# Zero products of two passes instead of one, one product made an addition, and GpSimd's weight folds behind the group norm's masked statistics

### Which function is being tuned?

```python
# linear attention, M = 16
Q, K, V = wq @ xf + bq, wk @ xf + bk, wv @ xf + bv
V = (max(xf) + mean(xf)) * V
Qf, Kf = softplus(Q).T, softplus(K)
KV = Kf @ V.T
norm = 1 / (Qf @ (sum(Kf) + 1e-6))
x = x + gamma * (Qf @ KV * norm)
# group norm of 32 groups, then attention of 8 heads of 16 channels
xn = (x - mean_group) * rsqrt(var_group + 1e-5) * gn_gamma + gn_beta
q, k, v = split(w_qkv @ xn + b_qkv)
x = x + w_proj @ (softmax(q.T @ k / 4) @ v) + b_proj
```

### What was edited?

The three `fill` groups ahead of the first projections become five products by `keep_clock`, of plain float32 zeros; the other groups go from 6, 2, 4, 8 and 14 float32r products to 4, 1, 4, 4 and 8 plain ones. GpSimd fills the float32 zeros (256 columns) first, in place of the float32r zeros (128 columns). The one-row product goes; its epsilon row is made for 16 partitions and added by VectorE as it takes the sum out of PSUM. GpSimd's folds wait for `gst_done`, the masked statistics of the group norm.

```diff
--- before.py
+++ after.py
@@ -101,8 +101,7 @@
         ones = sb("ones", [P, P])
         zeros = sb("zeros", [P, HID])
         eps_ln, eps_gn = sb("eps_ln", [P, 1]), sb("eps_gn", [P, 1])
-        eps_row = sb("eps_row", [1, C + 1])
-        zeros_r = sb("zeros_r", [P, P], F32R)
+        eps_row = sb("eps_row", [M0, C + 1])
         ident_r = sb("ident_r", [P, P], F32R)
 
         pick = sb("pick", [P, 4, H1, 4, D1], F32R)
@@ -328,11 +327,10 @@
         def _(pool):
             st = Steps(pool, pool_step)
 
-            pool.memset(zeros_r[:, :].bitcast(F32), 0.0).then_inc(zeros_ready, 1)
+            pool.memset(zeros[:, :], 0.0).then_inc(zeros_ready, 1)
             pool.memset(ones[:, :], 1.0)
             st.link(pool.memset(eps_row[:, :], 0.0))
             pool.memset(eps_row[:, C:C + 1], SUM_EPS).then_inc(consts_ready, 1)
-            pool.memset(zeros[:, :], 0.0).then_inc(zeros_ready, 1)
             pool.memset(eps_gn[:, :], GN_EPS)
             pool.memset(eps_ln[:, :], LN_EPS)
             pool.memset(v0[:, :, C:C + 1], 1.0)
@@ -357,6 +355,7 @@
                 pool.tensor_tensor(wfold[i][:, :, 1:C], wraw[i][:, :, 1:C],
                                    wraw[i][:, :, 0:1].to_broadcast([P, NH, C - 1]), ALU.subtract).then_inc(fold_done, 1)
 
+            pool.wait_ge(gst_done, 1)
             fold(2, "wv", B_ABV)
 
             st.link(pool.memset(mo[:, :, C:C + 1], 0.0))
@@ -391,23 +390,15 @@
                     pe.matmul(PS[:, bank, 0:P], zeros[:, 0:P], zeros[:, 0:P], start=True, stop=True)
 
 
-            def fill(n, bank):
-
-                for _ in range(n):
-                    pe.matmul(PS[:, bank, 0:P], zeros_r[:, :], zeros_r[:, :], start=True, stop=True)
-
 
             pe.wait_ge(zeros_ready, 1)
-            fill(3, GN_BANK)
-            pe.wait_ge(consts_ready, 1)
-            pe.matmul(PS[0:M0, KV_BANK, 0:C + 1], ones[0:1, 0:M0], eps_row[:, :], start=True, stop=False)
-            fill(6, GN_BANK)
+            keep_clock(5, GN_BANK)
             pe.wait_ge(loaded["a"], 16)
             for c in range(NCH):
                 i = pe.matmul(PS[:, ZV_BANK[c], 0:2 * M0 + C], x_in[:, P * c:P * c + P], in_a[:, A_Z:A_Z + 2 * M0 + C],
                               start=True, stop=True)
             i.then_inc(zv_ready, 1)
-            fill(6, GN_BANK)
+            keep_clock(4, GN_BANK)
 
             pe.wait_ge(loaded["b"], 16)
             pe.wait_ge(sp_done, 1)
@@ -417,25 +408,25 @@
             pe.wait_ge(consts_ready, 2)
             pe.wait_ge(v0_done, 1)
             for c in range(NCH):
-                i = pe.matmul(PS[0:M0, KV_BANK, 0:C + 1], sp_t[:, c, 0:M0], v0[:, c, :], start=False, stop=(c == NCH - 1))
+                i = pe.matmul(PS[0:M0, KV_BANK, 0:C + 1], sp_t[:, c, 0:M0], v0[:, c, :], start=(c == 0), stop=(c == NCH - 1))
             i.then_inc(kv_ready, 1)
-            fill(2, GN_BANK)
+            keep_clock(1, GN_BANK)
             pe.wait_ge(kvs_done, 1)
             pe.wait_ge(spq_done, 1)
             for c in range(NCH):
                 pe.matmul(PS[:, W0_BANK[c], 0:C + 1], spq[:, P * c:P * c + P], kvs[:, :], start=True, stop=True).then_inc(w0_ready, 1)
-            fill(4, GN_BANK)
+            keep_clock(4, GN_BANK)
 
             pe.wait_ge(w0_done, 2)
             for c in range(NCH):
                 i = pe.transpose(PS[:, W0T_BANK, P * c:P * c + P], w0_tok[:, c, :], ident)
             i.then_inc(w0t_ready, 1)
-            fill(8, W0_BANK[0])
+            keep_clock(4, W0_BANK[0])
 
 
             pe.wait_ge(gst_done, 1)
             pe.matmul(PS[:, GN_BANK, 0:G4 * NSTAT], gmat, gst[:, :, :].rearrange("p j s -> p (j s)"), start=True, stop=True).then_inc(gstat_ready, 1)
-            fill(14, W0_BANK[0])
+            keep_clock(8, W0_BANK[0])
 
 
             def fold_out(h):
@@ -1021,7 +1012,7 @@
             st.link(dve.scalar_tensor_tensor(gg[:, :], gsum[:, :], 1.0 / T, gmax[:, :], ALU.mult, ALU.add))
             st.link(dve.tensor_scalar(gg[:, :], gg[:, :], bcol(B_GAMMA), None, ALU.mult))
             dve.wait_ge(kv_ready, 1)
-            dve.tensor_copy(kvs[:, :], PS[0:M0, KV_BANK, 0:C + 1]).then_inc(kvs_done, 1)
+            dve.tensor_tensor(kvs[:, :], PS[0:M0, KV_BANK, 0:C + 1], eps_row[:, :], ALU.add).then_inc(kvs_done, 1)
 
             dve.wait_ge(w0_ready, 2)
             dve.reciprocal(rden[:, :], PS[:, W0_BANK[0]:W0_BANK[0] + 2, C]).then_inc(rden_done, 1)
```

### What does the profiler show before the change?

How to read it: one execution, slowest core, us unless ns; L and a number is a source line. 1 busy time by engine, 2 the same in 40 slices (tenths; PEclk the granted TensorE clock), 3 DMA queues, 4 the chain that set the end, 5 groups by cost and what they waited for, 6 DMA issues and landing times.

```text
span 98.9 us, 1914 instructions; the slowest of 8 cores (95.8 to 98.9 us)
## 1 busy us (share of the span) xinstructions
PE 93.1 (94%) x684; PEld 83.0 (84%) x684; DVE 58.8 (59%) x200; ACT 48.0 (49%) x116; POOL 24.2 (25%) x52
## 2 busy tenths in 40 slices
PE   5989999979999979989999999999999999999990
PEld 3957999669977669867899999899999999898880
DVE  4541452337376557367748424693869798698921
ACT  4031132322645424851657636923689787651740
POOL 7054559799996000000000000005000000000000
PEclk9999999999999999999999999999999999999999
DMA  2989999970000000000000000000000000000001
GB/s 48 193 271 291 287 337 361 330 259 7 7 0 0 0 0 10 3 0 0 0 0 7 0 0 0 0 0 7 0 0 0 0 0 10 0 0 0 0 0 53
DMA packets 2058, 6.14 MB, mean 62 GB/s; under 512 B 241, under 2 KB 1026, under 8 KB 1794
## 3 DMA queue, kind: packets, MB, share of 16 engines
q1 hardware_dynamic: 2048, 6.03, 20.0%
q10 hardware_dynamic: 2, 0.00, 0.0%
HBM read 5.90 MB, written 0.13 MB: 61 GB/s over the span
## 4 chain that ended last, share of the span: by engine, by line
PE 88%; DVE 6%; ACT 2%; issue 1%; POOL 0%; DVEq 0%; POOLq 0%
PE PS L397 9%; PE PS L673 8%; PE PS L391 5%; PE PS L453 4%; PE PS L755 4%; PE PS L746 4%; PE PS L767 3%; PE PS L489 3%; PE PS L467 3%; PE PS L502 2%; PE PS L444 2%; PE PS L657 2%; PE PS L758 2%; PE PS L658 2%; PE PS L662 2%; PE PS L732 2%
## 5 line engine op out<-in xcount | busy, mean ns | idle before, releaser
L397 PE MATMUL PS<-zeros_r 128*128 128x128 f32 x43 | 11.0, 425 | 1.0 <-POOL zeros_r L331 1.0
L397 PEld LDWEIGHTS PS<-zeros_r 128*128 128x128 f32 x43 | 9.9, 329 | 2.0 <-issue 1.1
L381 POOL TENSOR_TENSOR xs_hi<-xs,zeros 128x256 fp32r<-128x256 f32 x1 | 0.7, 729 | 35.7 <-DVE xs L1139 35.7
L391 PE MATMUL PS<-zeros 128*128 128x128 f32 x64 | 8.5, 275 | 0.0
L673 PE MATMUL PS<-w,hT 128*128 128x128 f32 x64 | 8.4, 278 | 0.0
L673 PEld LDWEIGHTS PS<-w,hT 128*128 128x128 f32 x64 | 7.7, 191 | 0.5 <-issue 0.5
L1224 DVE SCALAR_TENSOR_TENSOR tok<-PS,comb,tok 128x128 f32<-128x128 f32 x16 | 4.9, 346 | 5.3 <-PE PS L673 5.2
L938 ACT ACTIVATE hT<-PS,in_b 128x256 f32<-128x256 f32 x16 | 6.6, 470 | 3.0 <-PE PS L673 2.9
L391 PEld LDWEIGHTS PS<-zeros 128*128 128x128 f32 x64 | 7.9, 194 | 0.0
L962 ACT ACTIVATE p<-PS,mn 128x256 f32<-128x256 f32 x16 | 6.7, 473 | 1.1 <-DVE mn L1245 0.5
L1065 DVE TENSOR_REDUCE mx<-PS 128x2 fp32r<-128x512 f32 x8 | 5.1, 684 | 2.9 <-PE PS L467 2.9
(11 more groups left out here) (249 smaller groups left out, 231.1 us busy)
## 6 DMA issues: line engine op xcount, KB each, us to landing
w<-dram_w SPq DMA_DIRECT2D x2, 1024.0 KB, 13.5
wraw<-dram_wv SPq DMA_DIRECT2D x1, 576.0 KB, 6.7
woT<-dram_wo SPq DMA_DIRECT2D x1, 576.0 KB, 8.5
wraw<-dram_wq SPq DMA_DIRECT2D x1, 576.0 KB, 9.8
wraw<-dram_wk SPq DMA_DIRECT2D x1, 576.0 KB, 11.0
wf1raw<-dram_wf SPq DMA_DIRECT2D x1, 256.0 KB, 14.0
wf<-dram_wf SPq DMA_DIRECT2D x1, 256.0 KB, 14.2
in_b<-dram_b SPq DMA_DIRECT2D x1, 251.5 KB, 3.5
```

The source lines that it names most:

```text
L391: pe.matmul(PS[:, bank, 0:P], zeros[:, 0:P], zeros[:, 0:P], start=True, stop=True)
L397: pe.matmul(PS[:, bank, 0:P], zeros_r[:, :], zeros_r[:, :], start=True, stop=True)
```

### How fast was the old version?

| what | value |
|---|---|
| time, median of 2 runs | 100.63 us (100.42 to 100.85) |
| time of the profiled execution | 100.94 us |
| its span, slowest core (core 6) | 98.9 us |
| spans of cores 0, 2, 4, 7 | 95.8, 95.9, 96.2, 95.8 us |
| spans of cores 1, 3, 5 | 97.8, 97.5, 97.8 us |
| mean granted clock, of every core | 0.997 to 1.000 |
| TensorE busy on core 6 | 93.1 us (94%) |
| float32r zero products (L397) on core 6 | 43 products, 11.0 us |
| chain that ended last, share of TensorE | 88% |
| largest line of that chain | L397, 9% |

### What did the forecast say?

The prediction took the first 30 us to be bound by a chain of small steps on a TensorE at its lower speed. Its sum was 100.6 - 3.1 - 1.0 - 0.2 + 0.4 = 96.7 us, between 95.2 and 98.8.

### Did it help?

Run time went down by 5.0%.

The changed kernel takes 95.54 us (median of 11 runs) against 100.53 us for the kernel before (10 runs): a ratio of 0.9495, with a 95% interval of 0.946 to 0.953. It is 5.0 us faster. The ratio compares fast runs alone and leaves out two of the eleven, of 97.42 and 98.09 us, in each of which one core stands out (spans of 95.4 and 96.1 us). Its profiled execution took 95.35 us, and its slowest core has a span of 93.3 us where it had 98.9. The eight cores now lie between 92.3 and 93.3 us; before they lay between 95.8 and 98.9.

The account below looks back on a forecast made before the run.

Parts of the forecast that it names:

- the holes in the zero products: First 30 us: float32r zeros leave every second TensorE slot empty; closing them raises every core's clock between 6 and 16 us.
- The 3.1 us of lag of the slowest core: Up to the first values product: core 6 rises later than core 0; an early rise removes 3.1 us.
- The 1.0 us that all cores pay around the projections: Projections of xn: four passes shrink from 2.02 to about 1.0 us, small products behind them halve; about 1.0 us saved.
- The 0.2 us that the projections were to gain: Fills ahead of the projections: fourteen held TensorE 0.3 us beyond xn, eight fast plain products don't; 0.2 us saved.
- the charge of 0.4 us for the four plain products: Products beginning at 10.20 us: cost 0.8 us on a core still slow there, counted as 0.4 us lost.
- The rival forecast, 101.7 us: Zeros don't raise the clock; longer plain products delay transposes by 0.8 us, projections by 0.3; no chance of its own.
- the one-row product and the folds lie off the path: The one-row product and GpSimd's moved folds: off the path, no term in the sum.

### Why was the prediction right, and where it was off?

**The main cause, the holes in the zero products, was right.** The forecast read the slow start as a TensorE at its lower level whose float32r zeros left every second slot empty, and expected dense zeros to raise it before the projections of xn. They did, and this is the cause of the 5.0 us: with the zero products changed alone the kernel took 95.72 us, with everything else changed alone 99.91 us, and with the old float32r products merely streaming 256 columns instead of 128 it took 95.66 us. In the last kernel six products still took 1.65 us, as against 1.54 us before, so only the empty slots had gone. The Trainium skill, "TensorE: Matmul & The Clock Gate", Part 1, says of this clock that "the default state is throttled, and activity releases the throttle". The traces agree: cores that had been given products with holes for 15 us stayed at the pace of 1.2 GHz, and all eight of the changed kernel, given dense ones, were at that of 2.4 GHz by 7.6 us (with the zero products changed alone, two of the eight rose around 8.5 us).

**The 3.1 us of lag of the slowest core was right for the profiled execution.** The forecast took it from two cores of the kernel before, of which core 0 reached the first values product (L502) at 25.70 us and core 6 at 28.87. From the first stack copy (L865) to that product the slowest core went from 8.46 to 5.50 us, 2.96 us less, and the fastest one hardly changed (5.47 to 5.50 us). The time is that of the slowest of eight cores, and the moment of the rise scattered from 19 to 28 us between them (core 0 rose near 19.8 us, not around 21 as the forecast read it; its sum doesn't use that). In 27 other runs of the kernel before the slowest span was 97.8 to 100.6 us, in 19 of them 98.7 or more: most runs had a core that paid about the full lag, the others one that paid some 2 us.

**The 1.0 us that all cores pay around the projections was a little small.** From the start of the projections to the first stack copy every pass and the copies that wait for it come sooner on core 6: 3.84 to 2.45 us, 1.4 us less. The 0.2 us that the projections were to gain by no longer standing behind fourteen fills were 0.15 us.

**The step that failed is the charge of 0.4 us for the four plain products between the weighting and the transposes.** The forecast had the rise come anywhere between 6 and 16 us, so that some core would still be slow there and those products would delay its transposes. All eight cores rose between about 4.4 and 7.6 us, ahead of them. The four products took 1.16 us on core 6, where the four fills had taken 1.12, and the transposes began 0.25 us behind the weighted tokens (w_tok), where they had begun 0.17 us behind them: 0.08 us more. Instead the small real products ahead of xn got faster too, a term that the sum did not have at all: four passes of the keys' and values' product went from 1.04 to 0.64 us, the weighting from 1.23 to 0.71, and on core 6 the stretch from the first product to xn shrank from 11.82 to 10.30 us, 1.5 us. With the 0.4 us that the forecast charged, that is a swing of 1.9 us against it, which the start (0.1 us later, by the landing of the input) and the stretch behind the first values product (0.3 us longer) partly hid on core 6. The two profiled executions differ by 5.6 us (100.94 to 95.35); the medians differ by 5.0 us, since the profiled execution before was a little above its median. This missed term is the largest part of what lies between the forecast of 96.7 us and the measured 95.54.

**The rival forecast, 101.7 us, did not happen.** It asked that zeros don't raise the clock and that the longer plain products then only delay the chain. Zeros do raise it: 18 of the 22 records that core 6 had run by 7.0 us were zeros, and it had risen by 7.6 us.

**That the one-row product and the folds lie off the path was right for the size of the gain.** Without the one-row product alone the kernel came to 0.9958 of the kernel before (0.9912 to 1.0004), with the waiting folds alone to 1.001 (0.9965 to 1.0056). Both together gave 0.9895 (0.9854 to 0.9937), for which no mechanism was found; with four runs, the scatter of the rise between cores is not excluded.

### What carries over to other kernels?

Judge filler work for TensorE by how much of the time the array streams columns, not by whether the profile calls it busy: with 128-column float32r products the records show it busy without a gap from 10.2 to 16.5 us, at the lower level throughout, and the same products with 256 columns, in nearly the same time each, raised it early. Passes of plain float32 over 128 columns, 0.21 us from start to start at the lower level, did so too. Look for the level of the clock in the distance between products of one known size on every core, since the granted clock can read 1.00 all through a slow start; when cores differ in a stretch that has no transfer in it, compare that distance first. Raising the level once isn't enough where small dependent steps follow: the kernel with plain zeros only up to the first transposes, and float32r ones behind, took 99.23 us.

### What did the runs show of the hardware that was not expected?

**The level falls in products with holes, in some cores without any long idle time.** With plain zeros only in the groups up to the first transposes, and the 128-column float32r ones behind (99.23 us), seven of eight cores show a mean granted clock of 0.929 to 0.964, the one that did not fall 1.000. By the granted clock of short stretches, core 7 fell at about 9.9 us; in the 4.7 us up to 9.8 us TensorE had been busy for 4.36 us by the records. Cores 4, 2 and 6 fell at about 12.0, 13.1 and 13.2 us, with fills still running. Cores 3, 5 and 0 fell at 14.2 to 14.7 us, within the wait of 1.1 us for xn behind the last fills. In the changed kernel TensorE idles for 0.8 us there, with 256-column zeros for 0.9 us, and no core of the profiled executions falls; for these three cores it was not separated whether the holes or the slightly longer wait decided, and core 1 sat through the same 1.1 us without a fall. Dense zeros are no full safeguard either. In the run of 98.09 us of the changed kernel core 3 has a mean granted clock of 0.964 and a span of 96.1 us. In the profiled execution of the kernel with the zero products changed alone, the timeline of core 3 shows a group at the slow pace behind faster ones,

```profile
9.59 1.77 PE L390 MATMUL PS<-zeros 128*128 128x128 f32 x8
```

and that core has a mean granted clock of 0.982 and, with 94.4 us, the longest span of its run. Two us ahead of this group TensorE had waited 0.9 us for a step whose input landed late; that this wait brought the fall was not shown.

**The granted clock doesn't show a level that was never left.** From the stretches of core 6 of the kernel before, at the lower level:

```profile
10.20:16.50 6.30, 6.30 (x31) 6.30 (x31) 3.08 (x12) 1.98 (x5) 4.15 (x7) 1.00 1.01 324
```

The granted clock, third number from the end, reads 1.00 there, but 0.51 on the core that had risen and fallen, at the same pace of products. In these traces the column tells of a fall, not of a core that hasn't risen yet.

**An early VectorE can run into GpSimd's folds.** In the kernel before with 256-column float32r zeros (95.66 us), whose folds start as their weights land, these are two lines of the timeline of core 0:

```profile
10.04 2.09 POOL L357 TENSOR_TENSOR wfold<-wraw 128x1143 f32<-128x1143 f32 x1
...
11.02 1.15 DVE L1037 SCALAR_TENSOR_TENSOR gst<-stat,in_b 128x24 f32<-128x24 f32 x1
```

The masked statistics, two inputs from on-chip memory and 24 columns, took 1.15 us instead of 0.18 and ended at 12.17 us, just behind the fold's end at 12.13. On core 7 of the kernel with the zero products changed alone they took 0.70 us, with a fold that ended 0.04 us ahead of them. The Trainium skill, "SBUF — State Buffer", section "SBUF: two separate sides", calls the pair of ports that VectorE and GpSimd share "an exclusive lock, not a bandwidth split"; the two rows fit that. In the kernel before this step came at 12.55 to 13.03 us, behind the first fold and ahead of the second on all eight cores; the faster TensorE moves it to 10.7 to 11.7 us, into the first fold on a core whose weights land late. The fold's wait for this very step rules the meeting out: it took 0.18 us on all eight cores of the changed kernel. What that is worth in the median doesn't show here (0.9489 without the wait, 0.9495 with it, within both intervals); it guards against a delay on single cores, and that it brings time was not shown.
